# Four orders changed in one kernel: distance corrections in parts, high and low parts in turn, statistics beside updates, shared expert pieces rearranged

### What does this kernel compute?

```python
D = jnp.sqrt(jnp.maximum(aa + bb - 2.0 * ab, 0.0))
...
r = d_ij + jnp.minimum(jnp.minimum(up, left), diag)
...
contrib = small[i_idx] * valid[:, None].astype(small.dtype)
expanded = jnp.zeros((T_large, d), dtype=small.dtype).at[j_idx].add(contrib)
...
x = x + jnp.tanh(g_xattn[0]) * _L0_xattn_ref(ctx_1024, _layernorm(x, axis=-1))
...
scores = jax.nn.sigmoid(h @ gate_w.T)
topk_score, topk_ids = jax.lax.top_k(scores.T, cap)
eo = jax.nn.silu(g) * up
eo = jnp.einsum('ecf,edf->ecd', eo, down_w) + down_b[:, None, :]
shared = jax.nn.silu(jnp.einsum('bsd,fd->bsf', x, sh_gate_w)) * jnp.einsum('bsd,fd->bsf', x, sh_up_w)
shared = jnp.einsum('bsf,df->bsd', shared, sh_down_w)
return out + shared
```

### What does the change do?

It regroups work in four places and computes the same values. Corrections of quarter 1 run in two parts from row 18, of quarter 2 in four parts from row 64. ScalarE makes low parts two pieces behind the high parts, and the two small activations come last. In alignment VectorE's constants come before the first drawing, ScalarE begins each path tile as soon as its buffer is free, and the scale of one group is interleaved with the updates and statistics of the next. In routing the order of the shared expert's pieces, the rounds in which VectorE takes them, and the rounds of the low parts change.

```diff
-def refine(nc, h, step, b, done):
+def refine(nc, h, step, b, done, columns=slice(0, S)):
...
-        REFINE = {1: 30, 2: 92, 3: 156}
+        REFINE = {1: 18, 2: 64, 3: 156}
+        PARTS = {1: 2, 2: 4, 3: 1}
...
-                b, step = divmod(x, 3)
...
+                b, x = divmod(x, 3 * PARTS[q])
+                step, part = divmod(x, PARTS[q])
+                if part == 0:
...
+                refine(nc, h, step, b, newton, slice(part * S // PARTS[q], (part + 1) * S // PARTS[q]))
...
-                    if 0 <= t - begin < 3 * B:
+                    if 0 <= t - begin < 3 * B * PARTS[q]:
...
-            for k, i in HIGHS:
+            def lows(m):
+                for n in range(2 * m, 2 * m + 2):
+                    k, i = LOWS[n]
+                    act.wait_ge(part_done, n + 1)
+                    nc.scalar.activation(SOURCES[k][2][:, low(i)], bank[n % len(bank)][:, :], ACT.Copy).then_inc(part_low, 1)
+
+            for m, (k, i) in enumerate(HIGHS):
...
                 nc.scalar.activation(SOURCES[k][1][:, high(i)], SOURCES[k][0][:, high(i)], ACT.Copy).then_inc(part_high, 1)
+                if m >= 2:
+                    lows(m - 2)
+            for m in range(len(HIGHS) - 2, len(HIGHS)):
+                lows(m)
             act.wait_ge(g_in, 32)
             nc.scalar.activation(h["tg"][:, :], h["g"][:, :], ACT.Tanh)
             nc.scalar.activation(h["warm"][:, :], h["ident"][:, 0:2], ACT.Abs_reciprocal_sqrt, bias=1.0)
-            for n, (k, i) in enumerate(LOWS):
-                act.wait_ge(part_done, n + 1)
-                nc.scalar.activation(SOURCES[k][2][:, low(i)], bank[n % len(bank)][:, :], ACT.Copy).then_inc(part_low, 1)
...
-                if b:
-                    act.wait_ge(path_ready, ST * b)
...
+                    if b:
+                        act.wait_ge(path_ready, ST * (b - 1) + it + 1)
...
+            begin(2)
+            act.wait_ge(pch, 5)
             for s in range(SEG):
                 last = nc.scalar.activation(gz[:, :, s, E_ * s:E_ * (s + 1)], gT, ACT.Copy)
             last.then_inc(g_Te, 1)
-            begin(2)
             begin(3)
...
-                dve.wait_ge(pch, 5)
+                dve.wait_ge(pch, 3)
...
+            def beside(k, group):
+                lo, hi = GROUPS[group]
+                for step in range(4):
+                    if hi - lo == 4:
+                        update(lo + step)
+                    elif step < 2:
+                        update(lo + step)
+                    else:
+                        statistics(lo + step - 2)
+                    scale(k, step)
+                if hi - lo == 4:
+                    for t in range(lo, hi):
+                        statistics(t)
+
+            constants()
             dve.wait_ge(row_ready, 1)
             draw(0)
             draw(1)
-            constants()
             draw(2)
-            update(0)
-            statistics(0)
-            update(1)
+            for t in range(*GROUPS[0]):
+                update(t)
+            for t in range(*GROUPS[0]):
+                statistics(t)
+            variance(0)
+            beside(0, 1)
             draw(3)
-            statistics(1)
+            variance(1)
             for k in range(2, len(GROUPS)):
-                update(k)
-                statistics(k)
+                beside(k - 1, k)
+                variance(k)
+            for step in range(4):
+                scale(len(GROUPS) - 1, step)
...
-        PIECES = gates(0, 1, 2, 3, 4) + downs(0) + gates(5) + downs(1) + gates(6, 7, 8, 9, 10)
+        PIECES = gates(0, 1, 2, 3, 4, 5) + downs(0) + gates(6, 7) + downs(1) + gates(8, 9) + downs(2) + gates(10)
...
+        FIRST, EARLY = [("gate_up", 0, 0)], 6
...
-                MADE[next(r for r in range(DIGITS + 2) if made * DIGITS <= products * (r - 1) + 4 * DIGITS)].append(piece)
-        PLACES, LISTS, IDS = quarters(gates(11) + downs(2)), quarters(downs(3) + gates(12, 13)), quarters(downs(4))
-        REST, LAST = quarters(gates(14, 15) + downs(5)), quarters(downs(6, 7))
-        LOWS = {1: 1, 6: 2, 13: 3}
+                MADE[next(r for r in range(DIGITS + 2) if made * DIGITS <= products * (r - 1) + EARLY * DIGITS)].append(piece)
+        PLACES, LISTS, IDS = quarters(gates(11) + downs(3)), quarters(gates(12) + downs(4) + gates(13)), quarters(gates(14, 15))
+        REST, LAST = quarters(downs(5, 6)), quarters(downs(7))
+        LOWS = {3: 1, 5: 2, 11: 3}
...
+            make(FIRST)
             for r in range(DIGITS):
                 pe.wait_ge(t_done, r + 1)
                 nc.tensor.matmul(bank[6][:, 256:259], pm[:, 0, :], cnt[:, 0:3], start=True, stop=True).then_inc(off_done, 1)
-                make(BESIDE[r])
+                make([piece for piece in BESIDE[r] if piece not in FIRST])
```

More of the change, by code:

```diff
@@ L78, in squared_distances @@
         nc.scalar.activation(h["d2"][here, b, :], src[:, ::-1] if side else src, ACT.Relu, bias=h["aa"][here, q * B + b:q * B + b + 1]).then_inc(done, 1)
-def refine(nc, h, step, b, done):
-    r, d, y = h["root"][:, b, :], h["d2"][:, b, :], h["y"][:, b, :]
+def refine(nc, h, step, b, done, columns=slice(0, S)):
+    r, d, y = h["root"][:, b, columns], h["d2"][:, b, columns], h["y"][:, b, columns]
     if step == 0:
@@ L410, in accumulate_costs @@
         LATER = {1: (2, 0), 2: (2, 1), 3: (2, 2), 4: (2, 3), 5: (3, 0), 6: (3, 1), 7: (3, 2), 8: (3, 3)}
-        REFINE = {1: 30, 2: 92, 3: 156}
+        REFINE = {1: 18, 2: 64, 3: 156}
+        PARTS = {1: 2, 2: 4, 3: 1}
+        refined = lambda q, b, step: 3 * B * sum(PARTS[i] for i in range(1, q)) + 3 * PARTS[q] * b + PARTS[q] * step if q else 0
         length = lambda q: START[q + 1] - START[q]
@@ L424, in _ @@
                     for b in range(B):
-                        sp.wait_ge(newton, 3 * (B * (q - 1) + b + 1))
+                        sp.wait_ge(newton, refined(q, b, 3))
                         store_distances(sp, h, q, b, stored[q])
@@ L501, in correct @@
             def correct(q, x):
-                b, step = divmod(x, 3)
[L504 to L508, removed]
-                    else:
[L510 to L513, removed]
+                b, x = divmod(x, 3 * PARTS[q])
+                step, part = divmod(x, PARTS[q])
+                if part == 0:
+                    if step:
+                        dve.wait_ge(newton, refined(q, b, step))
+                    else:
+                        dve.wait_ge(y_ready, B * (q - 1) + b + 1)
+                        if q > 1:
+                            dve.wait_ge(stored[q - 1], 16 * SIDES * B)
+                        else:
+                            dve.wait_ge(h["stored"][b], 16 * SIDES)
+                refine(nc, h, step, b, newton, slice(part * S // PARTS[q], (part + 1) * S // PARTS[q]))
             def link(ins):
@@ L686, in inverses @@
                 if q > 1:
-                    act.wait_ge(newton, 3 * (n - B + 1))
+                    act.wait_ge(newton, refined(q - 1, b, 3))
                 squared_distances(nc, h, q, b, bank[4 + b], d_evac)
@@ L894, in align @@
         vch, pch = sem("vchD"), sem("pchD")
+        x_stats, newton = sem("x_statsD"), sem("newtonD")
         block = ctx.enter_context(nc.Block())
@@ L911, in _ @@
         def _(pool):
[L912 to L915, removed]
             nc.gpsimd.iota(iot[:, 0, :], pattern=[[1, P]], base=0, channel_multiplier=0).then_inc(pch, 1)
@@ L918, in _ @@
             nc.gpsimd.memset(T[:, :], 0.0).then_inc(pch, 1)
+            nc.gpsimd.iota(row[:, 0, :], pattern=[[P, HALF // P]], base=0, channel_multiplier=1, allow_small_or_imprecise_dtypes=True).then_inc(pch, 1)
+            pool.wait_ge(pch, 4)
+            nc.gpsimd.tensor_scalar(out=row[:, 1, :], in0=row[:, 0, :], scalar1=0.5, scalar2=None, op0=ALU.add).then_inc(row_ready, 1)
+            nc.gpsimd.memset(gz[:, :, :, :], 0.0).then_inc(pch, 1)
             for k in range(3):
@@ L958, in _ @@
             begin(1)
-            act.wait_ge(pch, 2)
+            begin(2)
+            act.wait_ge(pch, 5)
             for s in range(SEG):
@@ L1028, in draw, with update, statistics, variance @@
                                                    in1=begun[:, it, :], op0=ALU.is_ge, op1=ALU.is_equal).then_inc(path_ready, 1)
[L1030 to L1037, removed]
+            def update(t):
+                if t % 2 == 0:
+                    dve.wait_ge(sums, t // 2 + 1)
+                nc.vector.scalar_tensor_tensor(out=X[:, t, :], in0=bank[t // 2][:, t % 2 * D:(t % 2 + 1) * D], scalar=tg[:, 0:1],
+                                               in1=X[:, t, :], op0=ALU.mult, op1=ALU.add).then_inc(x_ready, 1)
+            def statistics(t):
+                dve.wait_ge(x_ready, t + 1)
+                nc.vector.bn_stats(bnst[:, t, :], X[:, t, :]).then_inc(x_stats, 1)
+            def variance(k):
                 tiles = slice(*GROUPS[k])
                 for t in range(*GROUPS[k]):
[L1040 to L1043, removed]
```

(18 more changed lines are left out.)

### What did one profiled run look like?

One profiled execution on the slowest core, in us unless ns is written; L12 is line 12 of the kernel. 1 busy time (PEld: TensorE's weight loads), 2 busy tenths in 40 slices (PEclk: granted clock), 3 DMA queues, 4 the chain that ended last, 5 costly groups with the idle time before them and its releaser, 6 DMA issues. The chain is left out here.

```text
span 742.8 us, 11058 instructions
## 1 busy us (share of the span) xinstructions
PE 601.8 (81%) x3567; PEld 479.0 (64%) x3567; DVE 613.6 (83%) x2397; ACT 359.7 (48%) x580; POOL 115.5 (16%) x114
## 2 busy tenths in 40 slices
PE   5598887647677105978888999999999999999994
PEld 3364343312222002467776788999999999999994
DVE  7589999999999789698777735888888888888882
ACT  5652663513313108567402005677666666667661
POOL 3000000000000000100000012333333333343321
PEclk9977999978879656999999999999999999999998
DMA  7232425033100044020710016666666666666411
GB/s 279 54 61 57 57 43 72 0 76 43 18 6 0 0 185 191 2 58 0 229 75 15 30 43 244 206 206 207 207 207 208 214 226 225 229 226 227 110 21 21
DMA packets 65992, 85.06 MB, mean 115 GB/s; under 512 B 42670, under 2 KB 55086, under 8 KB 59406
## 3 DMA queue, kind: packets, MB, share of 16 engines
q1 hardware_dynamic: 59790, 75.70, 31.8%
q0 software_dynamic: 6144, 8.65, 6.0%
HBM read 70.63 MB, written 13.71 MB: 114 GB/s over the span
## 5 line engine op out<-in xcount | busy, mean ns | idle before, releaser
L1532 PE MATMUL gps<-xgT,wt 128*128 128x256 f32 x768 | 113.0, 283 | 1.7 <-PEq L1148 1.7
L1532 PE MATMUL ups<-xgT,wt 128*128 128x256 f32 x768 | 113.0, 283 | 0.0
L1532 PEld LDWEIGHTS gps<-xgT,wt 128*128 128x128 f32 x768 | 101.2, 192 | 2.0 <-issue 2.0
L1532 PEld LDWEIGHTS ups<-xgT,wt 128*128 128x128 f32 x768 | 101.3, 192 | 0.0
L1586 ACT ACTIVATE silE<-gps,bT 128x256 f32<-128x256 f32 x128 | 60.8, 475 | 80.1 <-PE gps L1532 79.6
L1539 PE MATMUL ops<-wt,hidE 128*128 128x256 f32 x768 | 98.2, 284 | 0.0
L1539 PEld LDWEIGHTS ops<-wt,hidE 128*128 128x128 f32 x768 | 93.9, 190 | 0.1
L1626 DVE SCALAR_TENSOR_TENSOR hidden_full<-ups,bT,silE 128x256 f32<-128x256 f32 x128 | 61.7, 482 | 30.0 <-PE ups L1532 22.1
L472 DVE TENSOR_TENSOR_SCAN rows<-upper,entry_ring,dist 128x33 f32<-128x33 f32 x286 | 79.9, 279 | 6.4 <-DMA dist<-distances 1.3
L1507 POOL DMA_INDIRECT out_x<-sout,ids x32 | 55.7, 1741 | 177.5 <-DVE sout L1646 172.7
L1139 POOL DMA_INDIRECT xg<-token_rows,ids x32 | 47.4, 1482 | 140.3 <-DVE ids L1358 116.2
(11 more groups left out here) (308 smaller groups left out, 1067.8 us busy)
## 6 DMA issues: line engine op xcount, KB each, us to landing
wn<-w_experts SPq DMA_DIRECT2D x27, 1024.0 KB, 7.4
raw<-w_experts SPq DMA_DIRECT2D x21, 1024.0 KB, 7.9
distances<-root SPq DMA_DIRECT2D x32, 128.0 KB, 2.4
dist<-distances SPq DMA_DIRECT2D x16, 256.0 KB, 4.6
X<-x SPq DMA_DIRECT2D x4, 512.0 KB, 6.8
C<-in_C SPq DMA_DIRECT2D x1, 2048.0 KB, 14.5
token_rows<-wn SPq DMA_DIRECT2D x1, 2048.0 KB, 7.8
out_x<-sout SPq DMA_DIRECT2D x8, 256.0 KB, 2.1
```

Of the source, the lines that this page charges most:

```text
L1532: last = nc.tensor.matmul(ps[n % turn][:, :], wt[k][:, w, at:at + P], xgT[k][:, x, kc * CAP:(kc + 1) * CAP], start=(kc == 0 and i == 0), s ...
```

### How long did it take before?

| what | value |
|---|---|
| median of 3 runs | 743.29 us (742.76 to 743.29) |
| profiled execution, its own time | 744.56 us |
| its span | 742.8 us |
| busy: TensorE, VectorE, ScalarE | 601.8, 613.6, 359.7 us |
| stretch of the cost rows, 36 to 185 us | VectorE busy 140.1 of 149 us |
| stretch 250 to 313 us (tracing) | VectorE 54.1, ScalarE 24.2, TensorE 26.0 of 63 us |
| stretch 313 to 351 us (alignment) | VectorE 32.1, TensorE 30.6, ScalarE 26.7 of 38 us |
| stretch 351 to 420 us (routing) | TensorE 60.9, VectorE 54.2 of 69 us |
| one cost row with no other work in it | 0.55 us from scan to scan |

### Faster or slower?

Faster: a run takes 1.4% less time than it did.

The changed kernel takes 732.0 us (median of 4, 730.87 to 736.01) against 743.02 us before: a ratio of 0.986, 95% interval 0.9834 to 0.9886. Its profiled execution has a span of 729.5 us against 742.8, 13.3 us less; the two medians are 11.0 us apart, as the profiled execution of the kernel before took 1.5 us more than the median.

The account below looks back on a forecast made before the run. Up to about 447 us VectorE was taken to set the pace in most stages, with unchanged TensorE expert work behind. Four local savings, 2.5 + 3.3 + 3 + 3 = 12 us, gave 731.5 us, range 727 to 737.

Parts of the forecast that it names:

- Corrections in parts: Cost rows: 0.21 us of an inserted operation hides in row latency; halves cost 0.21 us, quarters 0.08; saves about 2.5 us.
- Low parts in turn: End of tracing: ScalarE's low parts begin some 9 us earlier and leave VectorE last; about 3.3 us saved.
- Alignment order: Alignment: constants first delay first drawing 2 us, give about 1; hiding scale chain saves 0.5 each group; 3 us taken.
- Shared pieces: Routing rounds: first piece ahead, earlier units and one more output recover about 3 of VectorE's 8.3 us waiting.
- The way to a slower kernel: Routing: fuller rounds stall both engines 1.9 us in each of 15 rounds, about 754 us; chance of slower 0.03.

### Why the time was right and two of its four terms were wrong

**The main cause.** The kernel got 1.4% faster (743.0 to 732.0 us, ratio 0.986, 0.9834 to 0.9886) mainly because the new order of the shared expert's pieces, with VectorE's low parts beside them in other rounds, ends TensorE's stalls in the 15 routing rounds. With the routing order alone the kernel took 733.9 us. The stretch from the first threshold operation to the first expert matmul fell from 94.6 to 85.7 us in the changed kernel; with the new tail but the rounds as before it took 93.4 us.

**The time.** The forecast was 731.5 us, the measured time 732.0, but not for the reasons given. The terms were 2.5, 3.3, 3 and 3 us. Measured by stretches of single profiles, they are about 2.8, 2.1 to 3.1, -2.4 and 8.9. Two errors of 5 to 6 us cancelled, so the agreement of the sum is chance.

**Corrections in parts: right.** The forecast let 0.21 us of every inserted operation hide in a cost row's latency and priced halves at 0.21 us and quarters at 0.08; a row took 0.75 and 0.62 us with them, 0.20 and 0.07 over the bare 0.55. Between the first and last row the changed kernel saved 3.46 us, of which 0.6 is a wait for ScalarE's marks that the kernel before had and the changed kernel's profiled execution had not. With that wait taken off, the stretch was 193.9 and 194.1 us in the two profiled kernels with the old corrections and 191.2 to 191.3 in five of the six with the new, so the saving of about 2.8 us is steady.

**Low parts in turn: right in size.** The forecast said that VectorE would end tracing last, 3.3 us sooner than ScalarE's copies used to. ScalarE finished its low parts at 302.0 us, VectorE tracing at 306.2. With the low parts in turn and the alignment function of before, the stretch from the end of tracing to routing took 41.93 us, against 45.07 in the kernel before and 43.99 in the one that changed the routing order alone, so the low parts gave 2.1 to 3.1 us.

**Alignment order: wrong sign.** The forecast gave 3 us: 1 for placing the constants first, since they would push the first drawing by only 2 us, and some 0.5 in each group for hiding the scale behind updates. The step that failed is that it counted VectorE's own time alone, and left out what TensorE and ScalarE do with a later hand-over. Once the low parts ran in turn, VectorE had 2.2 us of idle time left ahead of the first drawing, not 5.1, and the constants took 4.6 us there, since 1.4 us of two small conversions was lost to GpSimd's clearing beside them. So they pushed the first drawing by 3.1 us, all that they had taken between the drawings, and the third drawing then waited 1.74 us for the later gather. With GpSimd's clearing held back the first drawing came 1.4 us sooner, but that wait grew to 2.41. With only the constants moved back between the drawings, the way from the end of tracing to VectorE's low part of the shared expert's weights was 1.75 us shorter. The interleaved statistics cost 1.55 us: the scale of a group came later, ScalarE normalised later, and the next group's inverse is queued behind it; VectorE waited 5.5 us for inverses against 1.7 in the block order. With all of the alignment order undone the kernel took 728.3 us (ratio 0.9807, 0.979 to 0.9825), faster than the whole change.

**Shared pieces: right stall, priced on the wrong engine, at a third of its size.** The forecast took the 8.3 us that VectorE waited for the small product and guessed that the first piece ahead, earlier takes and one more output in the rounds would recover 3. The step that failed is the price: that list counts the waits of VectorE alone, and they fell by 5.9 us, to 2.4. The engine that decides this stretch is TensorE: it was busy 84.7 of 94.6 us and idle 9.9, and for the same matmuls it was busy 2.7 us longer than in the changed kernel, 1.7 of it by the clock after the first stall (7.7 us at 0.78, an estimate). The reorder took 6.2 us of idle and 2.7 us of busy time away. Of this the rounds give 7.7 us and the tail 1.2; with the first piece no longer ahead of the rounds the stretch took 86.3 us, so that piece is 0.6 of the former. The most visible stall was an output that needed a unit which VectorE took only in the next round: TensorE waited 2.04 us, and the granted clock was 0.78 in the next 7.7 us. The change's wider allowance for early takes adds nothing to the new order: the takes fall into the same rounds with either allowance, as its formula gives. With the old order it would take unit 3 a round earlier; no run tried that, and none moved the rounds of the low parts alone, so the share of the order, of the allowance and of the low parts' rounds in the 7.7 us is not shown apart. In the tail, units 14 and 15 ahead of the id lists lengthened the way to the ids by 1.6 us with the rounds as before, near the 1 us forecast, and shortened the way from there to the first expert matmul by 2.5.

**The way to a slower kernel: not seen.** The feared stall of both engines in every round did not come; VectorE's longest wait for the product was 0.5 us.

### What carries over to other kernels?

Price a reorder on the engine that is busiest in its stretch: its idle time and what it loses in clock are what can be gained, not the waits of the engine that waits for it. Here that was 9.9 and 2.7 us, of which 6.2 and 2.7 were won. When several changes are made at once, subtract each from the timeline that the others leave: idle time that one removes cannot be filled by another. Interleaving a chain with other work on one engine delays its end, so look first at what another in-order engine has queued behind that end.

### What did the runs show of the hardware?

A small conversion on VectorE can stop for as long as GpSimd writes: two that take 0.17 and 0.28 us took 1.62 and 1.67 us and ended when GpSimd's clearing of 1.85 us did; with the clearing held back until the first path tile was drawn they were short again. The Trainium skill, "SBUF — State Buffer", section "SBUF: two separate sides", says that VectorE, in its two-port modes, and GpSimd share a pair of ports as an exclusive lock, held for a whole instruction. The trace agrees: the first of the two began at 307.48, behind the clearing at 307.22. The path drawings, which read PSUM and SBUF, were not slowed: eight took 5.36 us with the moved clearing beside them, and 5.36 without.

TensorE's granted clock was lower behind some of its gaps, though not behind each: with the alignment order undone a gap of 1.60 us was followed by a clock of 1.00. The eight matmuls that spread the path's bounds over all partitions took 1.89 us at a clock of 1.00 before, close behind the low parts, and 3.31 us at 0.56 in the changed kernel, after 5.2 us of idle (timeline of TensorE, before and changed):

```profile
313.47 1.89 PE L1114 MATMUL aD<-alone,select 128*128 128x512 f16 x8 [0.94 <-PEq L747]
```

```profile
306.51 3.31 PE L1155 MATMUL aD<-alone,select 128*128 128x512 f16 x8 [5.18 <-PEq L750]
```

Here finishing one stage's TensorE work early made the next stage's start slow.

VectorE waits for ScalarE's marks at the start of the second and of the third group of exits, the latter while the path is traced. In eight profiles the first of these waits was between 0 and 2.0 us and the second between 1.5 and 4.2, for the same code; with the second taken off, the stretch from the rows to the end of tracing was 69.5 us in all eight. These waits are worth more than some of the differences looked for, and stretches are safer to compare than whole times.
